# Half the scores of a block's second unit with itself, its other half turned; the seams between blocks and layers reordered

### Which function is being tuned?

```python
def gat_layer(h, adj, W, b):
    att = h @ h.T / sqrt(128)                     # symmetric: att[i, j] == att[j, i]
    A = softmax(where(adj > 0, att, -9e15), axis=1) * 0.5
    A[d, d] += 0.5                                # first rows (by adj[:, 0]) become the identity
    return relu(A @ (h @ W.T + b))
h = relu(layernorm(x))
x = x + gat_layer(gat_layer(h, adj, W0, b0), adj, W1, b1)
h = relu(layernorm(x))
a_hat = adj + eye;  d = sum(a_hat, 1) ** -0.5
x = x + ((a_hat * d[:, None] * d[None, :]) @ h) @ W.T + b
```

### What was edited?

For blocks 1 to 7, the second unit of the block with itself (`shares`) gets only the second half of its score columns. The first half of its exponentials are transposes of those of the first unit (`turn_diag`, four transposes into `pTurn`), and its mask is done in two halves, one out of `pTurn`. Between the layers the epilogue's first steps for the last blocks come in another order, the sums of squares of blocks 6 and 7 move from VectorE to ScalarE, and block 6 is turned after the last mix and no longer before it. Each of the two biases has a semaphore of its own: the first features wait for the first bias, the seam between the layers for the second.

```diff
@@ -168,7 +168,7 @@
         def each(name, count):
             return [sem(f"{name}{k}") for k in range(count)]
 
-        x_loaded, w_loaded, bias_loaded, col0_loaded = each("x_loaded", NJ // RT), sem("w_loaded"), sem("bias_loaded"), sem("col0_loaded")
+        x_loaded, w_loaded, bias_loaded, col0_loaded = each("x_loaded", NJ // RT), sem("w_loaded"), each("bias_loaded", 2), sem("col0_loaded")
         zeroed, consts_ready, node_ready = sem("zeroed"), sem("consts_ready"), sem("node_ready")
         x_stats_made, x_means_made, x_var_ready = sem("x_stats_made"), sem("x_means_made"), sem("x_var_ready")
         x_rstd_ready, h_ready, h_ready_late = sem("x_rstd_ready"), sem("h_ready"), sem("h_ready_late")
@@ -188,6 +188,7 @@
         acc_kept, epi_step = each("acc_kept", 2), each("epi_step", 2)
         h1_turned, h1_high, h1_low = sem("h1_turned"), sem("h1_high"), sem("h1_low")
         early_scores = sem("early_scores")
+        diag_turned = each("diag_turned", 2)
         norm_top, norm_turned, norm_row, range_known = sem("norm_top"), sem("norm_turned"), sem("norm_row"), sem("range_known")
         deg_summed, deg_ready, dinv_ready = sem("deg_summed"), sem("deg_ready"), sem("dinv_ready")
 
@@ -302,6 +303,10 @@
             kind, b, at, _, _ = LOADS[k]
             return (RT * b + at,) if kind == "rows" else (2 * at, 2 * at + 1)
 
+        def shares(b, u):
+
+            return b > 0 and u == 2 * b + 1
+
         def chunk_of(k):
 
             if k < BEGIN:
@@ -360,7 +365,7 @@
             n = UNITS - 2 * b - 2
             if n >= 4:
                 return ("B", "C", "H", "MN" if n == 4 else "M", "" if n == 4 else "N")[v] if v < 5 and (v < n) else ""
-            return ("BC", "MN")[v]
+            return ("", "BC")[v]
 
         TINY_AT = 10
         LEFT = NB - 2
@@ -487,7 +492,7 @@
                         load_adj(kk)
                 if k in (0, 3):
                     row, b = (bias0, b0) if k == 0 else (bias1, b1)
-                    sp.dma_start(row[:, :], b.rearrange("(a d) -> a d", a=1).broadcast_to([P, P])).then_inc(bias_loaded, 16)
+                    sp.dma_start(row[:, :], b.rearrange("(a d) -> a d", a=1).broadcast_to([P, P])).then_inc(bias_loaded[k // 3], 16)
                 if k in X_AFTER:
                     load_rows(X_AFTER[k])
 
@@ -691,7 +696,19 @@
                 wait(act, prob_ready[L], g)
                 if g - 1 in PAIR:
                     act.wait_ge(exp_turned[L], 2 * PAIR[g - 1] + 2)
-                nc.scalar.activation(expo, pS[:, g % 2, :, :], ACT.Exp, scale=SCALE).then_inc(exp_ready[L], 1)
+                b, u = SEQ[g]
+                cols = slice(0, BW)
+                if shares(b, u):
+                    act.wait_ge(diag_turned[L], b)
+                    cols = slice(BW // 2, BW)
+                nc.scalar.activation(expo[:, :, cols], pS[:, g % 2, :, cols], ACT.Exp, scale=SCALE).then_inc(exp_ready[L], 1)
+
+            def norms(b):
+                act.wait_ge(epi_step[0], b * EPI[0] + 4)
+                for t in range(RT):
+                    last = nc.scalar.activation(square_of(b)[:, t, :], mixed[:, t, 0:E], ACT.Square,
+                                                accum_out=norm[:, RT * b + t:RT * b + t + 1])
+                last.then_inc(epi_step[0], 2)
 
             def first():
                 for g, (b, u) in enumerate(SEQ):
@@ -706,6 +723,7 @@
                         high_of_x(u // 2 + 1)
                     for k in range(first_casts.stop, casts_at[g + 1]):
                         cast_adj(k)
+                norms(NB - 2)
                 high_of_h1(NB - 2)
 
             def symmetric():
@@ -723,6 +741,7 @@
                 last_layer()
 
             first()
+            norms(NB - 1)
             high_of_h1(NB - 1)
 
             def guarded():
@@ -845,7 +864,7 @@
                 .then_inc(w_low_ready, 1)
             x_variances(1)
             x_normal(1)
-            dve.wait_ge(bias_loaded, 32)
+            dve.wait_ge(bias_loaded[0], 16)
             dve.wait_ge(feat_ones, 1)
             dve.wait_ge(consts_ready, 4)
             keep_feat(0, 0)
@@ -1077,6 +1096,13 @@
                 b, u = SEQ[g]
                 dve.wait_ge(exp_ready[L], g + 1)
                 wait(dve, prob_used[L], g)
+                if shares(b, u):
+                    dve.wait_ge(diag_turned[L], b)
+                    nc.vector.tensor_tensor(halves(weights)[:, :, 0, :], pTurn[:, :].rearrange("p (a i) -> p a i", a=2),
+                                            adj_unit(b, u)[:, :, 0, :], ALU.mult)
+                    nc.vector.tensor_tensor(halves(weights)[:, :, 1, :], halves(expo)[:, :, 1, :], adj_unit(b, u)[:, :, 1, :],
+                                            ALU.mult).then_inc(prob_ready[L], 1)
+                    return
                 nc.vector.tensor_tensor(halves(weights), halves(expo), adj_unit(b, u), ALU.mult).then_inc(prob_ready[L], 1)
 
             def mask_turned(L, g, k):
@@ -1152,11 +1178,12 @@
 
             first()
             last = NB - 1
+            dve.wait_ge(prob_used[0], len(SEQ))
+            for letter in "ABC":
+                first_post(last, letter)
             low_of_h1(last - 1)
-            dve.wait_ge(prob_used[0], len(SEQ))
-            for letter in "ABCMN":
-                first_post(last, letter)
             dve.wait_ge(epi_step[0], NB * EPI[0])
+            dve.wait_ge(bias_loaded[1], 16)
             nc.vector.tensor_reduce(largest[:, :], norm[:, :], AX_X, ALU.max).then_inc(norm_top, 1)
             keep_feat(1, 0)
             dve.wait_ge(norm_turned, 1)
@@ -1309,12 +1336,23 @@
             turn_h(0)
             stay_busy(WARM[2])
 
-            def unit_scores(b, u):
-                rows = slice(b * BW, (b + 1) * BW)
+            def unit_scores(b, u, half=False):
+                rows = slice(b * BW + half * BW // 2, (b + 1) * BW)
                 for h in range(2):
                     cols = slice((2 * u + h) * P, (2 * u + h + 1) * P)
-                    mm = product3(pS[:, u % 2, h, :], high[:, cols], low[:, cols], high[:, rows], low[:, rows])
+                    mm = product3(pS[:, u % 2, h, half * BW // 2:BW], high[:, cols], low[:, cols], high[:, rows], low[:, rows])
                 return mm
+
+            def turn_diag(L, g):
+
+                b, u = SEQ[g]
+                pe.wait_ge(exp_ready[L], g + 1)
+                wait(pe, turned_ready[L], 2 * PAIRS_BEFORE[b])
+                for h in range(2):
+                    for hh in range(2):
+                        mm = nc.tensor.transpose(pTurn[:, (2 * h + hh) * P:(2 * h + hh + 1) * P],
+                                                 prob[:, 0, hh, (2 + h) * P:(3 + h) * P], ident[:, :])
+                mm.then_inc(diag_turned[L], 1)
 
             def first_scores(g):
 
@@ -1330,7 +1368,7 @@
                     pe.wait_ge(feat_ready[0], u // 2 + 1)
                 if L == 0 and g == UNITS + 1:
                     pe.wait_ge(tiny_ready[0], 1)
-                unit_scores(b, u).then_inc(scores_ready[L], 3 if L == 1 and g == 2 else 1)
+                unit_scores(b, u, shares(b, u)).then_inc(scores_ready[L], 3 if L == 1 and g == 2 else 1)
 
             def mix(L, b, u, buf, g, begin=0):
                 pe.wait_ge(prob_ready[L], g + 1)
@@ -1380,6 +1418,8 @@
                     v = u - 2 * b
                     if g + 1 < len(SEQ):
                         scores(0, g + 1)
+                        if shares(*SEQ[g + 1]):
+                            turn_diag(0, g)
                     if g - 1 in PAIR:
                         mix_turned(0, g - 1, 1)
                     if g == 2:
@@ -1391,8 +1431,9 @@
                     if g == len(SEQ) - 1:
                         pe.wait_ge(exp_ready[0], g)
                         first_scores(0)
+                    mix(0, b, u, 1, g, 2 * b)
+                    if g == len(SEQ) - 1:
                         turn_h1(NB - 2)
-                    mix(0, b, u, 1, g, 2 * b)
                     if 0 < b < NB - 1 and v == 1:
                         pe.wait_ge(part_kept[0], PAIRS_BEFORE[b])
                         turn_h1(b - 1)
@@ -1465,6 +1506,8 @@
                     v = u - 2 * b
                     if 0 < g < len(SEQ) - 1:
                         scores(1, g + 1)
+                        if shares(*SEQ[g + 1]):
+                            turn_diag(1, g)
                     if g - 1 in PAIR:
                         mix_turned(1, g - 1, 1)
                     if g in PAIR:
```

### What does the profiler show before the change?

One profiled execution on the slowest core, in us unless ns is written; L12 is line 12 of the kernel. 1 busy time (PEld: TensorE's weight loads), 2 busy tenths in 40 slices (PEclk: granted clock), 3 DMA queues, 4 the chain that ended last, 5 costly groups with the idle time before them and its releaser, 6 DMA issues.

```text
span 937.7 us, 16951 instructions
## 1 busy us (share of the span) xinstructions
PE 924.5 (99%) x6736; PEld 856.2 (91%) x6736; DVE 575.4 (61%) x1143; ACT 404.9 (43%) x728; POOL 71.2 (8%) x73
## 2 busy tenths in 40 slices
PE   6999999999999999999999999999999999999998
PEld 6999999999999999989999999999999999888886
DVE  4666565566565666685555765665766678765543
ACT  5656566565565556412111121211212122786664
POOL 3455100000000000005100000000000000000000
PEclk9999999999999999999999999999999999999999
DMA  8999999999999798500000000000000000301000
GB/s 223 231 246 239 223 222 247 214 208 232 230 199 243 202 238 208 99 1 1 1 5 12 13 1 1 12 13 12 12 1 12 24 12 28 107 26 34 23 12 25
DMA packets 110419, 95.94 MB, mean 102 GB/s; under 512 B 72704, under 2 KB 83712, under 8 KB 110336
## 3 DMA queue, kind: packets, MB, share of 16 engines
q1 hardware_dynamic: 109824, 94.60, 41.9%
q0 software_dynamic: 80, 0.02, 0.1%
q10 hardware_dynamic: 432, 0.20, 0.1%
HBM read 73.81 MB, written 4.19 MB: 83 GB/s over the span
## 4 chain that ended last, share of the span: by engine, by line
PE 95%; DMA 1%; DVE 1%; issue 1%; ACT 1%; SPq 1%; POOL 0%; DVEq 0%; ACTq 0%; POOLq 0%
PE pAcc L1344 27%; PE pMisc L1427 21%; PE pTurn L1414 10%; PE pS L1251 7%; PE pS L1249 7%; PE pS L1250 7%; PE pS L1452 6%; PE pS L1451 6%; PE pMisc L1436 1%; DMA chunk<-in_adj_dram 1%; DVE prob L1080 1%; DMA bias<-in_L_gnn_b_dram 0%; SPq L472 0%; DMA x_in<-in_x_dram 0%; PE pS L1263 0%
## 5 line engine op out<-in xcount | busy, mean ns | idle before, releaser
L694 ACT ACTIVATE prob<-pS 128x1024 f32<-128x1024 f32 x144 | 147.4, 1024 | 426.0 <-PE pTurn L1414 376.6
L1344 PE MATMUL pAcc<-feat,prob 128*128 128x129 f32 x2304 | 284.5, 277 | 3.9 <-DVE prob L1080 3.7
L1344 PEld LDWEIGHTS pAcc<-feat,prob 128*128 128x128 f32 x2304 | 270.2, 193 | 10.3 <-DVE prob L1080 10.2
L1080 DVE TENSOR_TENSOR prob<-prob,adjT 128x1024 f32<-128x1024 f32 x144 | 176.9, 1228 | 70.0 <-ACT prob L694 44.6
L1414 PE MATMUL pTurn<-ident,prob 128*128 128x128 f32 x896 | 134.4, 273 | 0.0
L1249 PE MATMUL pS<-high 128*128 128x512 f32 x288 | 125.4, 435 | 0.5 <-DVE low L796 0.5
L1427 PE MATMUL pMisc<-feat,turned_prob 128*128 128x129 f32 x896 | 118.4, 275 | 0.0
L1427 PEld LDWEIGHTS pMisc<-feat,turned_prob 128*128 128x128 f32 x896 | 113.1, 191 | 4.7 <-DVE tiny_row L855 0.2
L1251 PE MATMUL pS<-high,low 128*128 128x512 f32 x288 | 113.5, 394 | 0.0
L1250 PE MATMUL pS<-low,high 128*128 128x512 f32 x288 | 112.6, 391 | 0.0
L1414 PEld LDWEIGHTS pTurn<-ident,prob 128*128 128x128 f32 x896 | 106.0, 142 | 1.9
(11 more groups left out here) (165 smaller groups left out, 765.1 us busy)
## 6 DMA issues: line engine op xcount, KB each, us to landing
chunk<-in_adj_dram SPq DMA_DIRECT2D x124, 512.0 KB, 4.9
x_in<-in_x_dram SPq DMA_DIRECT2D x8, 256.0 KB, 4.3
x_block<-in_x_dram SPq DMA_DIRECT2D x8, 256.0 KB, 2.7
x_scratch<-mixed SPq DMA_DIRECT2D x8, 256.0 KB, 2.2
x<-x_scratch SPq DMA_DIRECT2D x8, 256.0 KB, 5.3
adjT<-nat SPq DMA_TRANSPOSE x124, 4.2
out_dram<-res SPq DMA_DIRECT2D x7, 256.0 KB, 2.1
chunk<-in_adj_dram SPq DMA_DIRECT2D x6, 256.0 KB, 4.9
```

The costliest lines, as they stand in the source:

```text
L694: nc.scalar.activation(expo, pS[:, g % 2, :, :], ACT.Exp, scale=SCALE).then_inc(exp_ready[L], 1)
L1080: nc.vector.tensor_tensor(halves(weights), halves(expo), adj_unit(b, u), ALU.mult).then_inc(prob_ready[L], 1)
L1344: mm = nc.tensor.matmul(pAcc[:, t // 2, (t % 2) * W:(t % 2 + 1) * W], prob[:, buf, h, t * P:(t + 1) * P], feat[:, 2 * u + h, :], start=(fi ...
```

### How fast was the old version?

| what | value |
|---|---|
| median of 3 executions | 938.61 us (938.3 to 938.65) |
| the profiled execution, its own time | 939.57 us |
| its span in the profile | 937.7 us |
| TensorE busy | 924.5 us (99%) |
| VectorE busy | 575.4 us (61%) |
| ScalarE busy | 404.9 us (43%) |
| chain that ended last | TensorE 95%, DMA 1%, VectorE 1%, issue 1%, ScalarE 1% |
| scores of a unit: one product of 512 columns (L1250), from start to end | 391 ns mean |
| mask of a unit (L1080), 1,024 elements | 1228 ns mean |
| mask of a turned half (L1088), 512 elements out of PSUM | 691 ns mean |

### Faster or slower?

Change in run time: -0.2%.

The kernel after takes 936.77 us (median of 20 executions, 935.76 to 938.44) against 938.66 us of the kernel before (median of 20): 1.89 us less, a ratio of 0.998 with a 95% interval of 0.9974 to 0.9986.

What follows compares the result with a forecast made beforehand. The prediction took TensorE to bound the kernel nearly everywhere, with 95% of the chain that ended last. Shared units 1.7, start 1.2 and seam between the layers 0.3 sum to 3.2 us saved: 935.4 us, range 932.4 to 938.6 us.

Steps and rivals of the forecast that it cites:

- 0.22 us saved per unit: Fourteen shared units on TensorE: six score products with half the columns, 6 x (0.23 - 0.12), less 0.44 us for four transposes.
- The second unit's mask gives some of it back: Mask of each shared unit: starts behind the mix before it, costs about 0.1 us more when split; 0.1 to 0.15 us left.
- The first bias alone lets the first mask start 1.2 us earlier: Kernel start: VectorE waits for the first bias alone, so the mask starts about 1.2 us earlier, when the adjacency tiles land.
- loads at 107 to 121 us: Where the chain runs through DMA: some of the start's 1.2 us may be lost again to these loads.
- The clock at the start: First mix, behind a 2.81 us wait: ran at half pace, 3.54 us for what later takes 1.8 to 2.0; no separate saving.
- The seam between the layers: Between the layers: last mix moves up over 1 us, then epilogue, squares and range test in series; 0.3 us saved, +/- 0.7.
- The strongest way to the other side: Shared units: if 256 columns cost as much as 512, each pays 0.44 + 0.1 us, 7.6 in all; slower given 0.09.
- the 1.7 us of the shared units: Fourteen shared units, blocks 1 to 7 in two layers: 0.1 to 0.15 us left per unit, some 1.7 us in all.
- the 1.2 us of the start: Kernel start: the saving counted in the sum for waiting for the first bias alone, 1.2 us.

### Why was the prediction right in the whole and wrong in the start?

The main cause of the 1.89 us is the second unit of each block with itself. With that part alone on the kernel before, for 13 of the 14 units, the time fell from 938.51 to 936.87 us, by 1.64 us (ratio 0.9983, interval 0.9975 to 0.9992). The forecast was 935.4 us with a range of 932.4 to 938.6; 936.77 us lies in it, 1.4 us nearer to the time before than forecast. A seam, below, is the place where one block ends and the next begins, and a step is what the kernel gains there on the kernel before.

- *A product of 256 columns at 0.12 us, between the 0.11 of 128 and the 0.23 of 512 columns, and 0.44 us for four transposes: 0.22 us saved per unit.* Right: the chain of the kernel after shows 0.12 and 0.44, and with the mask in one operation the seams of the second layer gave 0.22 to 0.23 us, but for one with 0.15.
- *The second unit's mask gives some of it back, because it may start only behind the mix before it and is split in two: 0.1 to 0.15 us left per unit, 1.7 us in all.* The mechanism is right. The split cost 0.04 to 0.06 us where about 0.1 was reckoned, so most seams kept more than forecast: 0.18 to 0.19 us each in the second layer of the kernel after. In the first layer two fell short of it: at block 4 0.16 us were lost, with an idle time of VectorE for which the profile gives no releaser, and at block 1, right behind a wait for loads, nothing was gained. In all 1.64 us were measured for 13 units. That the sum came so near to 1.7 is in part luck: the split was reckoned too dear, two seams gave nothing, and the two make up for each other.
- *The first bias alone lets the first mask start 1.2 us earlier, and most of that stays.* This is the term that failed. In the kernel after the first mix came 1.3 us earlier, and 1.07 us with this part alone; but with this part alone the kernel took 938.77 us against 938.51 (ratio 1.0002, interval 0.9993 to 1.0011). Behind the first mask the start hangs on loads of the adjacency: in four of the six traces, with an early bias or a late one, the third unit's mask waits for its tiles and starts at 26.4 to 26.9 us. In the kernel before it started at 27.27 us, held up by the mix before it, behind a first mix at a lowered clock; the three runs with a late bias whose first mix ran at full clock waited for the tiles there. The prediction saw that loads at 107 to 121 us might take some of the gain. They did so with this part alone, whose lead on the kernel before fell there from 0.99 to 0.43 us. But by the fifth unit runs with a late bias were as far ahead, by 0.9 us, so hardly any of that lead was the bias's.
- *The clock at the start.* The prediction named the slow first mix, at half pace, without pricing it. Before that mix TensorE sat idle for 2.81 us in the profiled execution before; then the granted clock fell to 0.50, the level of 1.2 GHz, from 19 to 22 us, and the mix took 3.54 us. In the kernel after TensorE sat idle for 1.75 us, and the clock was 0.50 from 15 to 18 us, so that score products of 512 columns came 0.43 us apart. Over 8 to 24 us it was 0.89 in both. In three other traces, all with the late bias, it stayed at 1.00 there after idle times of 1.45, 2.44 and 2.70 us: neither the change nor the length of this idle time decides it. Nor does it make the gain: the executions with a mean granted clock of 0.999 or 1.000 have median spans of 936.25 us before and 934.4 after, those with less 936.8 and 935.2, so 1.85 and 1.6 us less.
- *The seam between the layers: 0.3 us, give or take 0.7.* Right that the last mix moves up by over 1 us (1.47 us with this part alone) and that the work behind it comes in series; the first exponentials of the second layer gained 0.03 us with this part alone and 0.10 us in the whole change, which there includes block 7's second unit. The squares on ScalarE hold up the accumulation of block 7, which waited 1.51 us for them. The device time of that part alone rose to 939.74 us, but outside the span of its instructions (3.14 us in place of 1.8), for a reason that the traces don't show and that the kernel after doesn't have.
- *The strongest way to the other side, 256 columns as dear as 512, with 944.7 us.* It didn't come about: 0.12 against 0.23 us.

So the 1.7 us of the shared units came nearly as reckoned, the 1.2 us of the start did not come, and the seam between the layers gave at most 0.1 in place of 0.3.

### What carries over to other kernels?

Price a trade on the bounding engine by what each operation adds to its stream in the chain that ended last, and then look which other engine's work ends right beside it: here 0.22 us saved on TensorE became 0.18, because in the kernel before the mask beside it ended only 0.05 us before the mix, and a split mask took longer. A wait that is taken away at the start of a kernel is worth only what the next resource on that path leaves (here the adjacency tiles, 10 us later), so look at the waits of the next units before counting it. And steps between two traces, unit by unit, show effects of 0.1 us that the times of single executions, 2 to 4 us apart here, can't; but they too come from single traces.

### What was not expected of the hardware?

- The time outside the span was about 1.8 us for five of the programs and 3.14 us for one that differs from the kernel before in a few instructions between the layers. A difference of 0.1% in device time need not lie in the kernel's instructions: spans have to be compared beside times.
- Four squares of 128 elements with accumulation on ScalarE came 0.29 to 0.31 us apart (412.86 to 413.75 us for the first to the fourth), each with a record of 0.19 us for the accumulator behind it; VectorE did the same work on 512 elements in two operations of 0.68 and 0.69 us.
- The start differs between executions: with the same code there, the exponentials of the fifth unit came 0.43 us (shared units alone) and 0.91 us (seam between the layers alone) earlier than in the profiled execution before, and in the latter 1.61 us earlier by the middle of block 1, behind the wait for loads at 107 to 121 us.
- TensorE's clock at the start differs between executions too. In five programs with 11 to 29 executions each, those with a mean granted clock of 0.998 or less have median spans 0.55 to 0.8 us longer than the others. Of six traces three fell to 0.50 for some 3 us, after idle times of 1.75 to 2.81 us, and three did not, after 1.45 to 2.70 us.
